# One-core fusion layer with routed experts: the choice of experts leaves head 9, the gate's first product goes out piece by piece, and blocks load x columns twice

## The chip, the cores and the metric

One core of a Trainium2 chip runs the whole kernel. The metric is the device time of one execution in microseconds (us). TensorE does the matrix products (PE in the rows; PEld is its weight load), VectorE is DVE, ScalarE is ACT, GpSimd is POOL, and SyncE (SP) issues most DMA.

## The reference

```python
def reference(x, txt, ...):                      # x [64, 3, 224, 224], txt [64, 77, 192]
    h = tokens of the 16x16 patches of x         # [64, 196, 192]
    h = concatenate([h, txt], axis=1)            # [64, 273, 192]
    h = h + attention(layernorm(h))              # 12 heads of 16; a token does not see itself, except token 0
    h = h + ffn(layernorm(h))
def ffn(x):
    logits = gelu(x @ w1 + b1) @ w2 + b2         # w1 [192, 96], w2 [96, 8]
    routing = softmax(logits)
    topv, topi = top_k(routing, 2)               # two of 8 experts for each token, weights to sum 1
    z = gelu(x @ down_w[e] + down_b[e])          # down_w [8, 192, 256]
    moe = sum over both e of weight * (z @ up_w[e])
    return layernorm(x + moe) * gamma + beta
```

All of it is float32.

## The kernel before

Five stages follow one another: `tokenize`, `attend`, `route`, `run_experts`, `combine`. The first lasts to about 350 us of the profiled execution, `attend` from there to 2348, `route` to 2474, the experts' blocks to 2968, `combine` to the end.

**attend** walks over 64 images with a pipeline of steps. In step s the front work is done for image s (normalised tokens turned, q, k, v made), the row maxima of image s-2, the scores, exponents and products with v of image s-3, and the projection of image s-4. A step has 12 "heads", h = 0 to 11, and every engine goes through them in the same order. In each head PE makes `a_st` (the scores of the core image), the units of `BEFORE[h]`, `a_sm` (the scores for the maxima), then the units of `AFTER[h]` and `ROUTING[h]`. PE writes `a_sm` of head h+1 only when DVE has reduced that of head h (`a_mx`, L1379), and `a_st` of head h+1 only when ACT has taken the exponent of head h (`a_p`, L1031). The units share four banks of PSUM (`a_work`) in turn.

Fused into these steps is the routing of eleven twelfths of the rows (33 pieces of 448 rows, in 11 groups of three). A piece is loaded in one step; in the next its statistics are made and ACT normalises it (heads 8 to 11); in the next (its *turn step*) PE turns it (units T0, T1 in head 1). The turn step of a group's third piece is the group's *window step*: there the three products with w1 (`H0`, `H1`, `H2`, L864) stand in head 9, ACT takes the gelu of each (L997), and the products with w2 (`L0`, `L1`) stand in heads 10 and 11. The step after it is the *choice step*, with `L2` in head 0; the one after that the *prefix step*. The choice of two experts is a list of 40 small DVE operations (generator `choose`, mostly L1239 and L1243 on 112x96 floats) that `route_part` advances a given number of times after each head. In the choice step and the steps 5 to 8 after the load of the window's last piece, POOL also scatters rows to their slots (L788): six indirect DMAs in a step with such work, in parts of 2, 3 and 1, placed by `scatter` between POOL's other work.

At the end of each step DVE splits q and k into three bf16 parts: L1170 after head 7, L1172 after head 8, L1174 after head 9; POOL makes the last part (L832) as soon as L1174 is done.

**run_experts** does 76 blocks of 512 rows. SP loads a block (`x_rows`, one DMA, 7 buffers); PE turns it into two windows of 128 columns, 0 to 127 and 64 to 191 (L2029); DVE cuts the high bits (`x_top`, L38), ACT copies them (`x_st`, L2084), DVE subtracts to get the low bits (L2136: one operation of 64x512, one of 64x1024); PE makes `x_hid` with five products per half of the hidden width (L2040), ACT the gelu (`x_z`, L2092); DVE and ACT split z again (`x_z_top` L38, `x_zl` L2147, `x_zh` L2098); PE makes `x_up`; ACT and DVE scale the results (`x_y`), POOL scatters them (L2015). ACT also copies the expert's stacked weights (`x_down`, 5 tiles of 256 columns, L2076). DVE's order in block b is: split x of b+1, split z of b, results of b-1.

Of the kernel before, what the change touches and what calls it, by code (L numbers as in the profile page):

```python
# [5 lines left out]
ALU = mybir.AluOpType  # L6
# [25 lines left out]
THIRD = 64  # L32
# [342 lines left out]
def attend(nc, ctx, sems, sb_const, kept, tokens, txt, w_qk, b_qk, w_v, b_v, scale, w_proj, b_proj, w1, b1, w2, b2,  # L375
# [165 lines left out]
    ROUTING = [["L2"], ["T0", "T1"], [], ["P"], [], [], [], [], [], ["H0", "H1", "H2"], ["L0"], ["L1"]]  # L541
# [20 lines left out]
    class Step:  # L562
# [56 lines left out]
    with nc.Block() as block:  # L619
# [92 lines left out]
        def _(pool):  # L712
# [80 lines left out]
            def step(st_):  # L793
# [16 lines left out]
                scatter(st_.s, 0, 2)  # L810
# [15 lines left out]
                scatter(st_.s, 2, 3)  # L826
# [14 lines left out]
        def _(pe):  # L841
            def unit(name, st_):
# [140 lines left out]
        def _(act):  # L983
            def unit(name, st_):
# [11 lines left out]
                elif kind == "H":  # L996
                    ins = nc.scalar.activation(xT[j][:, 0, :], wb[0:RH, 0:PIECE], ACT.Gelu, bias=b1_sb[:, 0:1])  # L997
# [76 lines left out]
        def _(dve):  # L1074
# [278 lines left out]
            def route_part(h, s):  # L1353
# [45 lines left out]

def expert_weights(nc, ctx, kept, down_w):  # L1400
# [7 lines left out]
    kept["down_st"] = sb("k_down_st", [128, NE, NL, DH], F32R)  # L1408
# [5 lines left out]
def route(nc, ctx, sems, sb_const, kept, mixed, w1, b1, w2, b2, down_w, down_b, up_w):  # L1414
# [113 lines left out]
    RAW_PARTS = [2, 2 + M2]  # L1528
# [6 lines left out]
    def weight_split(i):  # L1535
# [9 lines left out]
        high, low = stack_windows(raw_w, top, stack)  # L1545
# [7 lines left out]
    with nc.Block() as blk:  # L1553

        @blk.sync
        def _(sp):
# [23 lines left out]
            for j, start in enumerate(WINDOWS):  # L1580
                dma(raw_down[:, :, j, :], down_w[:, start:start + 128, :].rearrange("n p o -> p n o"), raw_in[1])
# [171 lines left out]
        def _(dve):  # L1753
# [151 lines left out]
            for stack in (w1_st[0:THIRD, NL - 1, :], kept["down_st"][0:THIRD, :, NL - 1, :]):  # L1905
# [33 lines left out]
def run_experts(nc, ctx, sems, sb_const, kept):  # L1939
# [22 lines left out]
    rows = [sb(f"x_rows{p}", [128, SLOTS, ROW]) for p in range(XB)]  # L1962
    down = [sb(f"x_down{p}", [128, NL, DH], F32R) for p in range(2)]
# [32 lines left out]
    with nc.Block() as blk:  # L1996

        @blk.sync
        def _(sp):
            for b in range(BLOCKS):  # L2000
# [5 lines left out]
                sp.dma_start(rows[b % XB][:].rearrange("p t e -> p (t e)"),  # L2006
# [438 lines left out]
```

## Time and profile before

| what | value |
|---|---|
| median of 3 runs | 3194.98 us (3189.41 to 3195.51) |
| time of the profiled execution | 3202.92 us |
| span in its trace | 3201.2 us |
| busy, share of the span | PE 84%, DVE 68%, ACT 57%, POOL 52% |
| mean granted TensorE clock | 0.912 |

The span runs from the first to the last instruction in the trace. Times in rows are us from its start unless marked ns. The busy shares are means over five stages with different limits, so the stages are read one by one below.

### The profile page before, as it was taken

The numbers are of one execution on the slowest core, as the hardware profiler recorded it, in microseconds if no ns is written. First come the engines' busy times: TensorE is split into PE (matmuls) and PEld (weight loads), VectorE is DVE, ScalarE is ACT, GpSimd is POOL, SyncE is SP. The second block draws the span as 40 slices with busy tenths as digits, with TensorE's granted clock in tenths as the row PEclk, the third lists the DMA queues.
The fourth block names the chain that finished last, engine by engine and source line by source line (L and its number), as shares of the span: only waits on it lengthen the run. The fifth ranks groups of instructions, "written<-read, shape, count | busy, mean of one in ns | idle before, by whom it ended". The sixth has DMA issues, their size and how long they took to land. (4 is left out here: it accounts for less than half of the span.)

```text
span 3201.2 us, 65230 instructions
## 1 busy us (share of the span) xinstructions
PE 2680.1 (84%) x22360; PEld 1896.8 (59%) x22360; DVE 2192.2 (68%) x4857; ACT 1813.3 (57%) x3711; POOL 1675.6 (52%) x2251
## 2 busy tenths in 40 slices
PE   3998489999999999999999999999941999999343
PEld 3888456655565656565655565655531888888111
DVE  2555567766677776767676767676645888888486
ACT  3655245545454655455555555555433888888475
POOL 0000345546575857575757676666435566666354
PEclk9999799989899999899999999999965999999676
DMA  6664476646464656565646566466354344443796
GB/s 148 173 172 104 63 75 77 82 60 92 71 98 69 98 72 101 65 101 73 97 72 93 79 91 87 84 83 80 53 137 116 116 132 132 127 133 111 213 286 188
DMA packets 328485, 344.40 MB, mean 108 GB/s; under 512 B 47028, under 2 KB 286856, under 8 KB 324584
## 3 DMA queue, kind: packets, MB, share of 16 engines
q1 hardware_dynamic: 297480, 271.70, 48.7%
q0 software_dynamic: 29568, 59.00, 6.2%
q10 hardware_dynamic: 1120, 9.63, 1.0%
q8 instruction: 180, 2.95, 0.4%
q14 instruction: 137, 1.12, 0.1%
HBM read 157.02 MB, written 101.82 MB: 81 GB/s over the span
## 5 line engine op out<-in xcount | busy, mean ns | idle before, releaser
L1379 DVE TENSOR_REDUCE a_mx<-a_sm 128x2 f32<-128x546 f32 x768 | 555.6, 723 | 336.7 <-PE a_sm L952 308.6
L1031 ACT ACTIVATE a_p<-a_st 128x546 f32<-128x546 f32 x768 | 477.3, 621 | 290.6 <-PE a_st L949 280.2
L949 PE MATMUL a_sm<-a_kst,a_qst 96*128 96x273 bf16 x1536 | 375.7, 296 | 101.6 <-DVE a_mx L1379 91.7
L2015 POOL DMA_INDIRECT results_scratch<-x_y,x_rows x304 | 293.6, 966 | 211.6 <-ACT x_y L2106 140.4
L754 POOL TENSOR_SCALAR_AFFINE_SELECT a_p<-a_p 128x508 f32<-128x508 f32 (+1 forms) x384 | 266.0, 717 | 159.3 <-ACT a_p L1031 158.2
L949 PE MATMUL a_st<-a_qst,a_kst 98*128 98x273 bf16 x1536 | 324.3, 294 | 15.3 <-ACT a_p L1031 10.6
L952 PE MATMUL a_sm<-neg_diag,ident_bf 128*128 128x128 bf16 x1536 | 319.8, 228 | 0.0
L788 POOL DMA_INDIRECT sorted_scratch<-g_x,g_slot_of x264 | 268.3, 1016 | 75.0 <-issue 72.8
L949 PEld LDWEIGHTS a_sm<-a_kst,a_qst 96*128 96x128 bf16 x1536 | 154.1, 100 | 243.0 <-DVE a_mx L1379 179.1
L832 POOL TENSOR_TENSOR a_parts<-a_qkr,a_parts 96x1092 bf16<-96x1092 f32 x64 | 144.8, 2262 | 196.0 <-DVE a_parts L1174 195.8
L927 PE MATMUL a_work<-a_p,a_vst 128*32 128x273 f32 x3072 | 230.6, 420 | 17.7 <-POOL a_pl L759 17.7
L207 PE MATMUL t_prod<-t_w,t_pixT 128*128 128x191 f32 x1176 | 214.0, 331 | 28.5 <-ACT t_pixT L303 12.0
L889 PE MATMUL a_work<-a_hn_st,a_w_st 128*96 128x274 f32 x1280 | 229.7, 313 | 7.5 <-POOL a_hn_st L799 7.5
L999 ACT COPY a_oT<-a_work 128x273 f32<-128x273 f32 x192 | 74.4, 388 | 250.6 <-PE a_work L931 250.6
L207 PEld LDWEIGHTS t_prod<-t_w,t_pixT 128*128 128x128 f32 x1176 | 192.8, 193 | 34.0 <-issue 22.1
L2310 PE MATMUL f_hb<-f_h,f_add_beta 113*112 113x384 f32 x156 | 83.3, 707 | 135.4 <-DVE f_y L2371 103.0
L2040 PE MATMUL x_hid<-x_st,x_down 128*128 128x512 f32 x760 | 195.3, 403 | 0.4 <-ACT x_z L2092 0.4
L889 PEld LDWEIGHTS a_work<-a_hn_st,a_w_st 128*96 128x96 f32 x1280 | 173.5, 172 | 14.1 <-issue 4.8
L713 POOL MEMSET a_mh<- 128x3 f32 x1 | 0.1, 107 | 345.0 <-POOLq L151 345.0
L799 POOL TENSOR_TENSOR a_hn_st<-a_hnT,a_hn_top 64x546 fp32r<-64x546 f32 x64 | 102.3, 1598 | 146.3 <-DVE a_hn_top L38 146.3
L949 PEld LDWEIGHTS a_st<-a_qst,a_kst 98*128 98x128 bf16 x1536 | 97.3, 101 | 116.9 <-issue 57.7
L952 PEld LDWEIGHTS a_sm<-neg_diag,ident_bf 128*128 128x128 bf16 x1536 | 155.9, 101 | 4.8
(307 smaller groups left out, 6646.3 us busy)
## 6 DMA issues: line engine op xcount, KB each, us to landing
a_qst<-a_parts SPq DMA_DIRECT2D x384, 102.4 KB
a_kst<-a_parts SPq DMA_DIRECT2D x384, 102.4 KB
t_pix<-x SPq DMA_DIRECT2D x42, 896.0 KB, 18.8
x_rows<-sorted_scratch SPq DMA_DIRECT2D x76, 416.0 KB, 3.4
f_r<-results_scratch SPq DMA_DIRECT2D x78, 336.0 KB, 7.7
f_h<-mixed_scratch SPq DMA_DIRECT2D x39, 336.0 KB, 5.9
out<-f_y SPq DMA_DIRECT2D x39, 336.0 KB, 4.1
mixed_scratch<-a_hr SPq DMA_DIRECT2D x64, 192.0 KB
```

The lines of the kernel that those rows point to most:

```text
L207: last = pe.matmul(prod[w % 2][0:R, 0:E - 1], pixT[w % 2][:, k, :], w_sb[:, k, :], start=(k == 0), stop=(k == CH - 1))
L754: nc.gpsimd.affine_select(out=own, in_=own, compare_op=ALU.not_equal, fill=0.0, base=-skip, pattern=[[0, HG], [-1, TP - skip]], channel_mu ...
L788: nc.gpsimd.indirect_dma_start(out=kept["sorted"][:, :], out_offset=bass.IndirectOffsetOnAxis(ap=slot[j][g % 2][:, c:c + 1], axis=0), in_= ...
L832: nc.gpsimd.tensor_tensor(parts[:, 2], qk_rest[:], parts[:, 1], ALU.subtract).then_inc(split, 1)
L889: last = pe.matmul(wb[0:96, 0:EVEN], w_st[:, i, j * 96:(j + 1) * 96], hn_st[:, moving, 0:EVEN], start=(i == 0), stop=(i == NL - 1))
L927: pe.matmul(wb[i * STRIP:(i + 1) * STRIP, 0:NT], v_st[r][:, t, HG * j + i, :], prob[j][:, i, t, :], start=(t == 0), stop=False)
L949: last = pe.matmul(bank[:, t, 0:NT], left[0:rows, h, TILES[t]], right[0:rows, h, 0:NT], start=True, stop=not mask)
L952: last = pe.matmul(bank[:, t, TILES[t]], ident_bf[:, :], neg_diag[:, 0 if t == 0 else 1, :], start=False, stop=True)
L1031: nc.scalar.activation(prob[h // HG][:, h % HG], st[:, :, 0:NT], ACT.Exp).then_inc(exp_done, 1)
L1379: nc.vector.tensor_reduce(mx[:, :, h], sm[:, :, 0:NT], AX.X, ALU.max).then_inc(max_done, 1)
L2015: nc.gpsimd.indirect_dma_start(out=kept["results"][:, :], out_offset=bass.IndirectOffsetOnAxis(ap=rows[b % XB][:, t, E:E + 1].bitcast(I32) ...
L2040: last = pe.matmul(hid[M2 * (b % 2) + m][:], down[b % 2][:, i, m * 128:(m + 1) * 128], x_st[b % 2][:, moving, :], start=(i == 0), stop=(i ...
```

## The change

1. `ROUTING`: head 9 holds one unit `H0` instead of three, and it is done in every turn step, for the piece turned there, gelu included. `L0` to `L2` stay.
2. The list of `advance` in the choice step changes: heads 3 and 4 take three operations each instead of two, head 9 none instead of two. That of the prefix step gets smaller numbers in heads 8 and 9.
3. `scatter` issues in parts of 3, 2 and 1 instead of 2, 3 and 1.
4. In the experts, the tile of loaded rows gets 64 more columns: a second DMA brings columns 128 to 207 (80 of them, the token's number and gate among them) behind columns 0 to 191, so columns 128 to 191 stand there twice. The second window is now columns 128 to 191 twice over, high bits in its first half, low bits in its second. The stacked weights have 4 tiles instead of 5; there are still five products. DVE's subtractions become 128x512 and 64x512. The weights' low rows are loaded and split to match.

```diff
-    ROUTING = [["L2"], ["T0", "T1"], [], ["P"], [], [], [], [], [], ["H0", "H1", "H2"], ["L0"], ["L1"]]
+    ROUTING = [["L2"], ["T0", "T1"], [], ["P"], [], [], [], [], [], ["H0"], ["L0"], ["L1"]]
...
-                scatter(st_.s, 0, 2)
+                scatter(st_.s, 0, 3)
...
-                scatter(st_.s, 2, 3)
+                scatter(st_.s, 3, 2)
...
                 elif kind == "H":
-                    n = G * WINDOW[st_.s] + j
-                    turned = Step(LOAD_STEP[n] + 2)
+                    n = TURN[st_.s]
...
-                    ins = nc.scalar.activation(xT[j][:, 0, :], wb[0:RH, 0:PIECE], ACT.Gelu, bias=b1_sb[:, 0:1])
+                    ins = nc.scalar.activation(xT[TURN[st_.s] % G][:, 0, :], wb[0:RH, 0:PIECE], ACT.Gelu, bias=b1_sb[:, 0:1])
...
                 if s in CHOICE:
-                    advance(CHOICE[s], [1, 2, 0, 2, 2, 2, 2, 2, 2, 2, 0, 2][h])
+                    advance(CHOICE[s], [1, 2, 0, 3, 3, 2, 2, 2, 2, 0, 0, 2][h])
                 if s in PREFIX:
-                    advance(PREFIX[s], [3, 3, 2, 2, 2, 2, 2, 2, 2, 2, 0, 0][h])
+                    advance(PREFIX[s], [3, 3, 2, 2, 2, 2, 2, 2, 1, 0, 0, 0][h])
...
+DOWN_TILES = 4
+DOWN_PRODUCTS = ((0, 0), (1, 0), (0, 1), (2, 2), (3, 2))
...
-                sp.dma_start(rows[b % XB][:].rearrange("p t e -> p (t e)"),
-                             kept["sorted"][bass.ds(first, BLOCK)].rearrange("(p t) e -> p (t e)", t=SLOTS)
-                             ).then_inc(loaded[b % XB], 16)
+                block = kept["sorted"][bass.ds(first, BLOCK)].rearrange("(p t) e -> p t e", t=SLOTS)
+                sp.dma_start(rows[b % XB][:, :, 0:E], block[:, :, 0:E]).then_inc(loaded[b % XB], 16)
+                sp.dma_start(rows[b % XB][:, :, E:ROW + THIRD], block[:, :, 128:ROW]).then_inc(loaded[b % XB], 16)
...
-                for part, j, window in ((slice(0, 128), 0, 0), (slice(THIRD, 128), 2, 1)):
+                for part, j, window in ((slice(0, 128), 0, 0), (slice(0, THIRD), 2, 1)):
                     last = nc.scalar.copy(x_st[b % 2][part, j, :], x_top[b % 2][part, window, :])
...
-                for part, j, windows in ((slice(THIRD, 128), slice(1, 2), slice(1, 2)),
-                                         (slice(0, THIRD), slice(1, 3), slice(0, 2))):
-                    last = nc.vector.tensor_tensor(x_st[p][part, j, :], turned[part, windows, :],
-                                                   x_top[p][part, windows, :], ALU.subtract)
+                for part, j, window in ((slice(0, 128), 1, 0), (slice(THIRD, 128), 2, 1)):
+                    last = nc.vector.tensor_tensor(x_st[p][part, j, :], turned[part, window, :],
+                                                   x_top[p][part, window, :], ALU.subtract)
```

The order of DVE in heads 8 and 9 of a choice step. `a_mx` is the reduction of a head, `g_first` and `g_own` are operations of the choice, `a_qkr` and `a_parts` the split of q and k. Before:

```order
L1379 TENSOR_REDUCE a_mx<-a_sm 128x2
L1172 TENSOR_TENSOR a_qkr<-a_qk,a_parts 96x1092
L1239 TENSOR_TENSOR g_own<-g_rest,g_top 112x96
L1239 TENSOR_TENSOR g_own<-g_own,g_order 112x96
L1151 TENSOR_TENSOR a_hr<-a_work,a_hr 128x384
L1379 TENSOR_REDUCE a_mx<-a_sm 128x2
L1121 TENSOR_REDUCE a_mxl<-a_work 128x1
L1174 CAST a_parts<-a_qkr 96x1092
L1243 TENSOR_REDUCE g_first<-g_own 112x12
L1239 TENSOR_TENSOR g_own<-g_own,g_first 112x96
L1379 TENSOR_REDUCE a_mx<-a_sm 128x2 x2
```

The same place in the change:

```order
L1378 TENSOR_REDUCE a_mx<-a_sm 128x2
L1171 TENSOR_TENSOR a_qkr<-a_qk,a_parts 96x1092
L1242 TENSOR_REDUCE g_first<-g_own 112x12
L1238 TENSOR_TENSOR g_own<-g_own,g_first 112x96
L1150 TENSOR_TENSOR a_hr<-a_work,a_hr 128x384
L1378 TENSOR_REDUCE a_mx<-a_sm 128x2
L1120 TENSOR_REDUCE a_mxl<-a_work 128x1
L1173 CAST a_parts<-a_qkr 96x1092
L1378 TENSOR_REDUCE a_mx<-a_sm 128x2 x2
```

Nothing of the choice stands behind the last cast of `a_parts` any more; the last two operations stand in head 8.

The order of ACT from head 9 to head 10 of a turn step whose piece is the first of its group; `a_p` is a head's exponent. Before:

```order
L1024 COPY a_vst<-a_work 128x24x16
L1031 ACTIVATE a_p<-a_st 128x546 x2
L999 COPY a_oT<-a_work 128x273
L1001 ACTIVATE a_pl<-a_work 128x273
L1031 ACTIVATE a_p<-a_st 128x546
```

The same place in the change:

```order
L1023 COPY a_vst<-a_work 128x24x16
L1030 ACTIVATE a_p<-a_st 128x546
L996 ACT_TABLE_LOAD
L996 ACTIVATE a_raw_qkv<-a_work,g_b 96x448
L1030 ACT_TABLE_LOAD
L1030 ACTIVATE a_p<-a_st 128x546
L998 COPY a_oT<-a_work 128x273
L1000 ACTIVATE a_pl<-a_work 128x273
L1030 ACTIVATE a_p<-a_st 128x546
```

Between the two exponents stand a gelu and two table loads; the whole program has 74 table loads instead of 30.

## Rows read from the trace of the kernel before

**Rows 1.** Windows over step 35 and step 37: us, busy (count) per engine, PEclk, DMA

```profile
1385.40:1413.00 27.60, 26.13 (x268) 16.90 (x264) 19.86 (x51) 15.93 (x35) 22.25 (x30) 1.00 0.67 94
...
1445.70:1480.30 34.60, 29.11 (x251) 18.44 (x252) 28.07 (x70) 16.64 (x36) 21.78 (x32) 0.89 0.52 82
```

**Rows 2.** Timeline, head 9 of choice step 37: start, us, engine, what [idle before <-releaser]

```profile
1469.10 2.94 DVE L1239 TENSOR_TENSOR g_own<-g_own,g_first 112x96 f32<-112x96 f32 x1
...
1468.91 2.26 POOL L832 TENSOR_TENSOR a_parts<-a_qkr,a_parts 96x1092 bf16<-96x1092 f32 x1 [3.47 <-DVE a_parts L1174]
...
1472.73 0.41 PE L949 MATMUL a_sm<-a_kst,a_qst 96*128 96x273 bf16 x1 [3.44 <-DVE a_mx L1379]
```

**Rows 3.** Tile g_own over the execution: duration ns min/median/max, first and last start

```profile
L1239 DVE TENSOR_TENSOR g_own<-g_own,g_first x22: 257/1254/2946, 682.0 to 2233.5; 112x96 f32<-112x96 f32 x22
```

**Rows 4.** Windows over the 11 stretches behind a choice step's head 9: columns as in 1

```profile
1472.70:1486.30 13.60, 13.56 (x81) 7.22 (x82) 7.82 (x22) 5.43 (x12) 2.33 (x4) 0.50 0.45 58
```

**Rows 5.** Windows from a_mx of head 10 to head 3's next: us, its busy, PEclk

```profile
1471.96:1488.26 16.30, 3.63 (x5) 0.58 0.43 55
1628.03:1641.80 13.77, 3.63 (x6) 0.69 0.53 64
1406.30:1417.06 10.76, 3.64 (x5) 1.00 1.09 134
```

**Rows 6.** Timeline of head 9 and 10 of window step 36, PE, then ACT

```profile
1430.29 1.74 PE L864 MATMUL a_work<-a_raw_qkv,g_w 96*96 96x448 f32 x4
...
1434.88 0.40 PE L949 MATMUL a_st<-a_qst,a_kst 98*128 98x273 bf16 x2
...
1432.07 0.63 ACT L997 ACTIVATE a_raw_qkv<-a_work,g_b 96x448 f32<-96x448 f32 x1 [1.62 <-PE a_work L864]
...
1435.73 1.28 ACT L1031 ACT_TABLE_LOAD   x1
```

**Rows 7.** Timeline of PE, heads 10 and 11 of turn step 34, head 10 of step 35

```profile
1376.51 1.13 PE L927 MATMUL a_work<-a_p,a_vst 128*32 128x273 f32 x16 [0.28 <-POOL a_pl L759]
...
1378.85 0.41 PE L949 MATMUL a_st<-a_qst,a_kst 98*128 98x273 bf16 x2
...
1404.08 1.13 PE L927 MATMUL a_work<-a_p,a_vst 128*32 128x273 f32 x16 [0.96 <-POOL a_pl L759]
```

**Rows 8.** Timeline of DVE, choice step 37, head 4

```profile
1455.01 0.37 DVE L1239 TENSOR_TENSOR g_routing<-g_routing,g_rtotal 112x96 f32<-112x96 f32 x1
```

**Rows 9.** Timeline of one block of the experts, DVE and ACT

```profile
2745.01 1.21 DVE L38 TENSOR_SCALAR x_top<-x_turned 128x1024 uint32<-128x1024 uint32 x1
2746.25 1.92 DVE L2136 TENSOR_TENSOR x_st<-x_turned,x_top 64x512 fp32r<-64x512 f32 x2
2748.83 0.70 DVE L38 TENSOR_SCALAR x_z_top<-x_z 128x1024 uint32<-128x1024 uint32 x1 [0.65 <-ACT x_z L2092]
2749.56 1.22 DVE L2147 TENSOR_TENSOR x_zl<-x_z,x_z_top 128x1024 fp32r<-128x1024 f32 x1
2751.35 1.21 DVE L38 TENSOR_SCALAR x_top<-x_turned 128x1024 uint32<-128x1024 uint32 x1
...
2746.25 1.25 ACT L2084 CAST x_st<-x_top 128x512 fp32r<-128x512 f32 x2 [0.83 <-DVE x_top L38]
2747.53 1.27 ACT L2092 ACTIVATE x_z<-x_hid,k_downb 128x512 f32<-128x512 f32 x2
```

**Rows 10.** Groups by form and waits, 50 blocks of experts (2551 to 2868 us)

```profile
L2136 DVE TENSOR_TENSOR x_st<-x_turned,x_top 64x512 fp32r<-64x512 f32 x50 | 34.7, 695 | 1.7
...
PE x_turned L2029 <- DVE x_st L2136: 15.6, 50, 0.3
```

**Rows 11.** DMA queues: packets, MB, share of 16 engines; the 50 blocks, then 1300 to 1700

```profile
q1 hardware_dynamic: 7200, 21.30, 23.3%
q0 software_dynamic: 9590, 19.67, 17.6%
...
q1 hardware_dynamic: 48599, 27.48, 53.5%
```

More of the change, by code:

```diff
@@ L865, in unit @@
                 elif kind == "L":
-                    window = Step(WINDOW_STEP[(CHOICE if j == 2 else WINDOW)[st_.s]] + 2)
-                    pe.wait_ge(work_free[window.bank(f"H{j}")], window.turns(f"H{j}") + 1)
+                    hidden = Step(LOAD_STEP[G * (CHOICE if j == 2 else WINDOW)[st_.s] + j] + 2)
+                    pe.wait_ge(work_free[hidden.bank("H0")], hidden.turns("H0") + 1)
                     for t in range(TT):
@@ L1544, in weight_split @@
         top = w_top[i % 2][:, 0:2 * size].rearrange("p (a o) -> p a o", a=2)
-        high, low = stack_windows(raw_w, top, stack)
+        if which == 0:
+            high, low = stack_windows(raw_w, top, stack)
+        else:
+            high = [(stack[:, 0], top[:, 0]), (stack[:, 2], top[:, 1])]
+            low = [(stack[:, 1], raw_w[:, 0], top[:, 0]), (stack[0:THIRD, 3], raw_w[0:THIRD, 1], top[0:THIRD, 1])]
         return which, raw_w, top, high, low
@@ L1579, in _ @@
             load(1)
-            for j, start in enumerate(WINDOWS):
-                dma(raw_down[:, :, j, :], down_w[:, start:start + 128, :].rearrange("n p o -> p n o"), raw_in[1])
+            dma(raw_down[:, :, 0, :], down_w[:, 0:128, :].rearrange("n p o -> p n o"), raw_in[1])
+            for first in (0, THIRD):
+                dma(raw_down[first:first + THIRD, :, 1, :], down_w[:, 128:E, :].rearrange("n p o -> p n o"), raw_in[1])
             for m in range(M2):
@@ L1903, in table @@
                 assert at[0] == TABLE_OPS
[L1905 removed]
+            for stack in (w1_st[0:THIRD, NL - 1, :], kept["down_st"][THIRD:128, :, 3, :]):
                 nc.vector.memset(stack.bitcast(F32), 0.0).then_inc(zeros, 1)
@@ L1960, in ps @@
         return ctx.enter_context(nc.psum_tensor(name, shape, F32))
-    rows = [sb(f"x_rows{p}", [128, SLOTS, ROW]) for p in range(XB)]
-    down = [sb(f"x_down{p}", [128, NL, DH], F32R) for p in range(2)]
+    rows = [sb(f"x_rows{p}", [128, SLOTS, ROW + THIRD]) for p in range(XB)]
+    down = [sb(f"x_down{p}", [128, DOWN_TILES, DH], F32R) for p in range(2)]
     x_top = [sb(f"x_top{p}", [128, 2, N]) for p in range(2)]
@@ L2024, in turn @@
             def turn(b):
-                pe.wait_ge(loaded[b % XB], 16 * (b // XB + 1))
+                pe.wait_ge(loaded[b % XB], 32 * (b // XB + 1))
                 wait(pe, x_low_ready, b)
-                for w, start in enumerate(WINDOWS):
-                    for t in range(SLOTS):
-                        last = pe.transpose(turned[:, w, t * 128:(t + 1) * 128], rows[b % XB][:, t, start:start + 128],
-                                            ident[:])
+                for t in range(SLOTS):
+                    pe.transpose(turned[:, 0, t * 128:(t + 1) * 128], rows[b % XB][:, t, 0:128], ident[:])
+                for t in range(SLOTS):
+                    last = pe.transpose(turned[:, 1, t * 128:(t + 1) * 128], rows[b % XB][:, t, 128:256], ident[:])
                 last.then_inc(turned_ready, 1)
@@ L2038, in hide @@
                     wait(pe, z_ready, M2 * (b - 2) + m + 1)
-                    for i, moving in enumerate(MOVING):
-                        last = pe.matmul(hid[M2 * (b % 2) + m][:], down[b % 2][:, i, m * 128:(m + 1) * 128],
-                                         x_st[b % 2][:, moving, :], start=(i == 0), stop=(i == NL - 1))
+                    for i, (tile, moving) in enumerate(DOWN_PRODUCTS):
+                        last = pe.matmul(hid[M2 * (b % 2) + m][:], down[b % 2][:, tile, m * 128:(m + 1) * 128],
+                                         x_st[b % 2][:, moving, :], start=(i == 0), stop=(i == len(DOWN_PRODUCTS) - 1))
                     last.then_inc(hid_ready, 1)
```

14 lines of the change are left out of this document (7 added, 7 removed).

## The prediction

> **What bounds the kernel now.** The page comes first: PE is busy for 84% of the span, so the question in each stage is what keeps PE from its next product. A table of windows by step answers it for `attend`, where the three parts of the change on routing lie. Step 35, which scatters and makes a piece's statistics but chooses nothing, takes 27.60 us with PE busy for 26.13 at the full clock (granted 1.00, 2.4 GHz); choice step 37 takes 34.60 us with PE busy for 29.11, DVE busy for 28.07 and a mean granted clock of 0.89 [rows 1]. So an ordinary step is PE's, a choice step is not.
>
> The timeline of head 9 of step 37 tells where it breaks [rows 2]. DVE's last operation of the choice there, `g_own<-g_own,g_first`, reads two tiles of SBUF and takes 2.94 us. It starts 0.19 us after POOL's L832 (2.26 us) and ends 0.87 us after it. PE, which needs the reduction queued behind it, stands idle for 3.44 us. The same operation stands 22 times in the execution, at least 0.257 us long, with a middle of 1.254 us between two kinds, up to 2.946 us [rows 3]: twice per group, the first in head 6, where it is short, the second in head 9, long each of 11 times. Directly behind that idle time the granted clock is 0.50 (1.2 GHz) for 13.60 us, with PE busy for 13.56 of them [rows 4]. Eleven stretches of this kind are in the trace, one behind each choice step's head 9, seven of 13.6 us and four of 10.2. What they cost is read from the distance between PE-bound reductions: head 10 to head 3 of the next step takes 16.30 us behind a choice step (like it seven), 13.77 in step 42 (like it four), and 10.76 in step 35 [rows 5].
>
> In `run_experts` a block takes 6.34 us (2745.01 to 2751.35), and the timeline shows a ring that closes in DVE and ACT with gaps of 0.03 us: `x_top` 1.21, the two copies on ACT 1.25, the gelu 1.27, `x_z_top` 0.70, `x_zl` 1.22, the results, the next `x_top` [rows 9]. DVE's subtractions L2136 (1.92 us) run beside the two ACT members and end 0.66 us before DVE needs to go on, at the wait of 0.65 us on the gelu [rows 9].
>
> **The change part by part**
>
> 1. *The last two operations of the choice leave head 9.* The stalled one falls from 2.94 to 0.26 us, the floor of its own row [rows 3]: 2.68 x 11 = **-29.5 us**. Who queues behind it is the reduction of head 9, then `a_sm` on PE; all of it was on the path.
>
> 2. *The clock.* Without 3.44 us of idle PE I expect no half clock there. The eleven distances of head 10 to head 3 are (7 x 16.30 + 4 x 13.77) / 11 = 15.4 us at most, 4.6 over the undisturbed 10.76 [rows 5]. The ten operations of the choice that stay in those heads are DVE's and partly hidden; I give them 0.9. (4.6 - 0.9) x 11 = **-41 us**. Bounds: 0 if the clock falls as before, -51 if those ten cost nothing.
>
> 3. *Heads 3 and 4 get three operations.* DVE is late there, so what is put in is paid: at the 0.26 us of the short ones [rows 3], or a little more, I take 0.6 for the two, x 11 = **+6 us**. One of its neighbours took 0.37 us beside POOL's work instead of the short operations' 0.26 [rows 8]; a whole POOL instruction waited out, as with L832, would be worse.
> The Trainium skill says in *GPSIMD Engine Reference*, § Specifications, that GpSimd and VectorE share their SBUF interfaces and contend when a DVE instruction has two SBUF inputs. Rows 2 show it. By that rule the moved operations can be caught by POOL's other work in heads 3 and 4 as well, where rows 8 show 0.11 us; the sum would then lose more of part 1.
>
> 4. *H0 in each turn step.* A window step's three products take 4.59 us (1430.29 to 1434.88), 1.53 each [rows 6]. Two per group leave the window step and come back one each in two turn steps: -33.7 + 33.7 = 0 on PE. They also fill PE's wait for POOL's mask, 0.28 us in a step like 34 and 0.96 in one like 35 [rows 7]: about -7 us over 22 steps.
> ACT pays two table loads of 1.28 us for each moved gelu: 44 x 1.28 = 56 us [rows 6]. The first load lies ahead of the wait on the product (the gelu waited 1.62 us for PE, after its load) and costs nothing. The second stands between gelu and the exponent of head 10, which PE needs for `a_st` of head 11. From the end of H0, ACT needs 0.63 + 1.28 + 0.63 = 2.54 us; PE needs up to 0.40 for `a_st` of head 10 and 2.34 from the products with v to `a_st` of head 11 (1376.51 to 1378.85) [rows 6, 7], 2.74 at most. So it just fits; in the nine turn steps where ACT also normalises a row tile in head 9 I take it to be late by 0.5, and elsewhere a little by the semaphores' delay: +7 us. Sum **0**; bounds -7 and +56.
>
> 5. *Scatters 3, 2, 1.* The third one moves from before POOL's second mask to before its first. The second mask released PE 0.96 us late in step 35 [rows 7]; about ten steps are like it and are not helped by H0. The exponents end soon after, so I take 0.4: **-4 us**, bounds 0 and -10. The queue it is moved ahead of, POOL's first mask, feeds products that come over 2 us later.
>
> 6. *The experts' blocks.* The subtraction of 64x1024 becomes 128x512, at the price of the form of 512 columns, 0.695 us [rows 10]; L2136 as a whole falls from 1.92 to about 1.4. It is not in the ring; its slack grows from 0.66 to about 1.2 us. PE waits for it 0.3 us per block [rows 10], but PE starting sooner only waits longer later, because the ring is what paces. ACT's weight copy loses 256 of 1280 columns, and waits for `x_top` behind it anyway (0.83 us) [rows 9]. **0 us.** Bounds: -0.3 x 76 = -23, if PE and not the ring paced.
> The cover on the other side is DMA. A block was 128 packets of rows; it will be 512 of 768 B and 512 of 320 B. Now q1 takes 23.3% and q0 17.6% of 16 engines over 317 us, that is 23.6 and 17.8 engine-us per block. In `attend`, where q1's packets are small, one took 0.535 x 6400 / 48599 = 0.070 us [rows 11]. 1024 x 0.070 + 17.8 = 90 engine-us, or 5.6 us on 16 engines, under the ring's 6.34 but near. The wait is hidden by seven buffers.
>
> 7. *The prefix step* changes nothing: of 40 operations 21 are done before it, and the remaining 19 ended in head 8 with the old numbers too.
>
> Sum: -29.5 - 41 + 6 + 0 - 4 + 0 = **-68.5 us**. The profiled execution took 3202.92 (span 3201.2); it would take 3134. The median lies 7.9 lower, so the forecast is **3126 us**.
>
> **The rivals**
>
> - *The clock falls all the same* (12%). For it: choice steps stay the thinnest for PE, and three operations in heads 3 and 4 open new gaps. Against: the long half-clock stretch begins each time just behind the 3.44 us. Part 2 is then 0: 3195 - 27.5 = 3167.
> - *PE paces the experts* (10%). For it: PE is the busiest engine there, with one gap of 0.3 us. Against: the ring's 0.03 us gaps. 3126 - 23 = 3103.
> - *The second table load is exposed* (8%). For it: 2.54 against 2.74 us or less leaves no room. Each of 44 loads on the path: +56, 3182.
> The Trainium skill gives in *ScalarE: Activation LUTs*, § What ACT_TABLE_LOAD costs, about 1380 ns of drain on top of the 1283 ns. The trace does not show it ahead of the load: from the `a_st` that follows the last product (1434.88) to the load (1435.73) are 0.85 us, and the last gelu fills 0.63 of them; what lies behind the load no row here shows. By that rule 44 switches would cost 117 us of ACT instead of 56, and this rival would end near 3240.
> - *Slower: DMA becomes the experts' bound* (5%). The place is the load of a block, `x_rows`; it decides once a packet takes over (101.4 - 17.8) / 1024 = 0.082 us on average, and it eats the whole gain from 0.096. Nearest rows: 0.070 us for small packets; against it speaks that. At 0.11 us a block takes (112.6 + 17.8) / 16 = 8.15 us, +1.8 x 76 = +138: 3264.
> The Trainium skill says in *DMA: Bandwidth & Descriptors*, § Specifications, that a transfer under 512 B is not at line rate, because of a read-modify-write; the 320 B rows are such.
> - *The move misses its aim* (3%): another operation is caught by L832, and the stall stays: 3195 - 5 = 3190.
>
> **How the numbers follow.** The forecast has 62%. The range runs from 3090 (the forecast with the experts' 23 us and the ten hidden operations' 10) to 3170 (clock rival included); it leaves out the exposed loads, the DMA bound and the miss. A measurement of this kernel can tell about 0.2%, 6 us. Slower than that: the DMA rival, 0.05 with some of a harsher table load; the same: 0.03, the missed aim; faster: 0.92.
>
> **What would show it.** `g_own<-g_own,g_first` at 0.3 us or less all 22 times; granted clock 1.00 behind head 9 of the choice steps; choice steps near 30 us; window steps near 29.5 and turn steps 1.3 to 2 longer; 74 table loads, with PE's wait for `a_p` under 0.7 us in head 11 of turn steps; blocks still at 6.34 us, with a longer wait of `x_z_top` on the gelu. Wrong: half clock in the choice steps, blocks shorter than 6.3 us, or PE waiting for `x_rows`.

## The result, and the profile after

| what | before | after |
|---|---|---|
| median of 4 runs each, on one chip | 3195.24 us (3189.41 to 3201.03) | 3120.56 us (3115.04 to 3126.13) |
| ratio, with its 95% interval | | 0.9766 (0.9739 to 0.9794) |
| profiled execution, its span | 3202.92, 3201.2 | 3116.56, 3114.8 |
| busy share: PE, DVE, ACT, POOL | 84, 68, 57, 52% | 84, 69, 59, 53% |
| mean granted TensorE clock | 0.912 | 0.937 |

The change saves 74.7 us between the medians. Between the two profiled executions it is 86.4, since the one of before lay 7.7 above its median and the one of after lies 4.0 below its own.

Where it went is read from two tiles that stand in every block of work: the reductions `a_mx` (768 of them, first and last start) bracket `attend`, and `x_top` (76) brackets the experts. Of before:

```profile
L1379 DVE TENSOR_REDUCE a_mx<-a_sm x768: 682/728/731, 395.7 to 2312.8; 128x2 f32<-128x546 f32 x192
...
L38 DVE TENSOR_SCALAR x_top<-x_turned x76: 1209/1214/1225, 2478.9 to 2954.4; 128x1024 uint32<-128x1024 uint32 x76
```

and of after (the lines of the new file stand one less in `attend`, seven or eight more in the experts):

```profile
L1378 DVE TENSOR_REDUCE a_mx<-a_sm x768: 682/728/731, 392.5 to 2236.8; 128x2 f32<-128x546 f32 x192
...
L38 DVE TENSOR_SCALAR x_top<-x_turned x76: 1212/1215/1225, 2402.0 to 2868.2; 128x1024 uint32<-128x1024 uint32 x76
```

`attend` gives 1917.1 - 1844.3 = 72.8 us, the experts 475.5 - 466.2 = 9.3. These brackets are used for the experiments below too.

**The choice step.** The tile g_own, as in [rows 3]: the stalled operation now takes its floor 22 times of 22.

```profile
L1238 DVE TENSOR_TENSOR g_own<-g_own,g_first x22: 258/259/260, 676.8 to 2159.0; 112x96 f32<-112x96 f32 x22
```

Head 9 of step 37, against [rows 2]: DVE has the sum of the projection and two reductions there and no operation of the choice, POOL's L832 meets none, and PE waits 0.22 us for the reduction instead of 3.44.

```profile
1424.39 0.73 DVE L1378 TENSOR_REDUCE a_mx<-a_sm 128x2 f32<-128x546 f32 x1
1425.04 0.43 DVE L1120 TENSOR_REDUCE a_mxl<-a_work 128x1 f32<-128x273 f32 x1
1425.61 0.72 DVE L1173 CAST a_parts<-a_qkr 96x1092 bf16<-96x1092 f32 x1
1426.26 0.72 DVE L1378 TENSOR_REDUCE a_mx<-a_sm 128x2 f32<-128x546 f32 x1
...
1426.42 2.25 POOL L832 TENSOR_TENSOR a_parts<-a_qkr,a_parts 96x1092 bf16<-96x1092 f32 x1 [4.68 <-DVE a_parts L1173]
...
1427.03 0.29 PE L948 MATMUL a_sm<-a_kst,a_qst 96*128 96x273 bf16 x1 [0.22 <-DVE a_mx L1378]
```

Windows of after, columns as in [rows 1]: step 32 and step 37 (choice), step 36 (window), step 34 (turn); then, as in [rows 5], from `a_mx` of head 10 to that of head 3 behind choice step 32 and behind step 35.

```profile
1250.32:1280.75 30.43, 27.10 (x269) 17.12 (x267) 25.07 (x66) 16.19 (x37) 20.96 (x30) 1.00 0.57 87
1396.48:1429.99 33.51, 29.84 (x269) 18.11 (x267) 25.49 (x67) 16.32 (x37) 20.73 (x30) 0.90 0.51 81
...
1366.77:1396.48 29.71, 29.20 (x286) 19.19 (x284) 19.26 (x46) 17.96 (x36) 20.48 (x31) 1.00 0.78 105
1311.41:1339.68 28.27, 27.67 (x270) 17.60 (x268) 18.50 (x38) 17.94 (x36) 19.90 (x30) 1.00 0.69 100
...
1277.02:1288.87 11.85, 10.85 (x113) 6.76 (x112) 10.41 (x27) 7.88 (x18) 7.57 (x11) 1.00 1.05 107
1363.50:1374.12 10.62, 10.52 (x110) 6.53 (x109) 6.39 (x16) 8.02 (x18) 8.52 (x11) 1.00 1.23 125
```

Of the eleven long half-clock stretches [rows 4] none is left. From `a_mx` of head 10 to that of head 3 the eleven choice steps took 15.2 us on average before and take 11.7 now. In step 37 the mean is still 0.90: that is another, shorter stretch, at heads 0 to 2. Five choice steps have such a one, of 3.4 to 6.8 us; before six had one, of 3.4 to 13.6.

**Waits of PE in `attend`**, before and then after (us in total, times, longest):

```profile
PE a_work L927 <- POOL a_pl L759: 17.7, 21, 2.5
PE a_st L949 <- ACT a_p L1031: 10.6, 31, 0.7
```

```profile
PE a_st L948 <- ACT a_p L1030: 15.5, 41, 0.7
PE a_work L926 <- POOL a_pl L759: 5.7, 4, 1.9
```

The waits for POOL's mask lose 12 us, and those for the exponent gain 5; which part of the change does what is read from the experiments.

**The experts.** A block takes 6.23 us (the two `x_top`), against 6.34 in [rows 9]. ACT's two copies take 1.14 us instead of 1.25: the second starts 0.1 us before the first ends. The gelu behind them starts 0.09 us before the copies end, where it started 0.03 us after them [rows 9]; so `x_z_top` comes 3.58 us after `x_top` instead of 3.82. Half of that is lost again: from `x_z_top` to the next `x_top` it is 2.65 us instead of 2.52, since the results (`x_y`) now start 0.03 us after `x_zl` ends, and started 0.08 us before its end. What holds them up is not shown.

```profile
2662.73 1.22 DVE L38 TENSOR_SCALAR x_top<-x_turned 128x1024 uint32<-128x1024 uint32 x1
2663.98 1.40 DVE L2143 TENSOR_TENSOR x_st<-x_turned,x_top 128x512 fp32r<-128x512 f32 x2
2666.31 0.69 DVE L38 TENSOR_SCALAR x_z_top<-x_z 128x1024 uint32<-128x1024 uint32 x1 [0.93 <-ACT x_z L2100]
2667.04 1.23 DVE L2154 TENSOR_TENSOR x_zl<-x_z,x_z_top 128x1024 fp32r<-128x1024 f32 x1
2668.30 0.74 DVE L2162 TENSOR_SCALAR x_y<-x_up,x_rows 128x192 f32<-128x192 f32 x2
2668.96 1.22 DVE L38 TENSOR_SCALAR x_top<-x_turned 128x1024 uint32<-128x1024 uint32 x1
...
2663.98 1.14 ACT L2092 CAST x_st<-x_top 128x512 fp32r<-128x512 f32 x2 [1.17 <-DVE x_top L38]
2665.03 1.25 ACT L2100 ACTIVATE x_z<-x_hid,k_downb 128x512 f32<-128x512 f32 x2
```

DMA over 50 blocks (2472.5 to 2783 us), as in [rows 11]; `x_rows` comes in two transfers, which land in 3.6 and 3.7 us.

```profile
q1 hardware_dynamic: 52746, 27.84, 35.5%
```

### The profile page after: what moved, and what is told of

Read it like the earlier page. It is cut to its first block and busy times, and to the rows that moved or that the text cites. A ratio compares the mean times of both kernels' runs of the same rounds, so it can differ in the third digit from the quotient of the medians.

```text
span 3114.8 us, 65487 instructions
## 1 busy us (share of the span) xinstructions
PE 2620.1 (84%) x22360; PEld 1866.6 (60%) x22360; DVE 2140.0 (69%) x4857; ACT 1823.3 (59%) x3739; POOL 1646.3 (53%) x2251
## 3 DMA queue, kind: packets, MB, share of 16 engines
q8 instruction: 180, 2.95, 0.5%
q14 instruction: 139, 1.14, 0.1%
## 5 line engine op out<-in xcount | busy, mean ns | idle before, releaser
L948 PE MATMUL a_sm<-a_kst,a_qst 96*128 96x273 bf16 x1536 | 362.8, 288 | 92.1 <-DVE a_mx L1378 84.2
L948 PE MATMUL a_st<-a_qst,a_kst 98*128 98x273 bf16 x1536 | 313.4, 286 | 19.6 <-ACT a_p L1030 15.5
L951 PE MATMUL a_sm<-neg_diag,ident_bf 128*128 128x128 bf16 x1536 | 309.7, 222 | 0.0
L754 POOL TENSOR_SCALAR_AFFINE_SELECT a_p<-a_p 128x508 f32<-128x508 f32 (+1 forms) x384 | 248.5, 672 | 113.1 <-ACT a_p L1030 112.0
L788 POOL DMA_INDIRECT sorted_scratch<-g_x,g_slot_of x264 | 261.9, 992 | 73.4 <-issue 67.6
L832 POOL TENSOR_TENSOR a_parts<-a_qkr,a_parts 96x1092 bf16<-96x1092 f32 x64 | 144.7, 2261 | 259.2 <-DVE a_parts L1173 259.1
L926 PE MATMUL a_work<-a_p,a_vst 128*32 128x273 f32 x3072 | 221.4, 406 | 5.9 <-POOL a_pl L759 5.7
```

The costliest lines, as they stand in the source:

```text
L754: nc.gpsimd.affine_select(out=own, in_=own, compare_op=ALU.not_equal, fill=0.0, base=-skip, pattern=[[0, HG], [-1, TP - skip]], channel_mu ...
L788: nc.gpsimd.indirect_dma_start(out=kept["sorted"][:, :], out_offset=bass.IndirectOffsetOnAxis(ap=slot[j][g % 2][:, c:c + 1], axis=0), in_= ...
L832: nc.gpsimd.tensor_tensor(parts[:, 2], qk_rest[:], parts[:, 1], ALU.subtract).then_inc(split, 1)
L926: pe.matmul(wb[i * STRIP:(i + 1) * STRIP, 0:NT], v_st[r][:, t, HG * j + i, :], prob[j][:, i, t, :], start=(t == 0), stop=False)
L948: last = pe.matmul(bank[:, t, 0:NT], left[0:rows, h, TILES[t]], right[0:rows, h, 0:NT], start=True, stop=not mask)
L951: last = pe.matmul(bank[:, t, TILES[t]], ident_bf[:, :], neg_diag[:, 0 if t == 0 else 1, :], start=False, stop=True)
```

## The experiments

Eleven kernels. Each comes with its ratio to the kernel before, timed beside it on the same chip. What the changed kernel and one built on it differ by is worked out from the two ratios, each with its interval of some 6 to 9 us either way, so small differences are read from the brackets and rows.

### The four parts of the change, each alone

Kernel before, the two lists of numbers alone:

```
-                    advance(CHOICE[s], [1, 2, 0, 2, 2, 2, 2, 2, 2, 2, 0, 2][h])
+                    advance(CHOICE[s], [1, 2, 0, 3, 3, 2, 2, 2, 2, 0, 0, 2][h])
-                    advance(PREFIX[s], [3, 3, 2, 2, 2, 2, 2, 2, 2, 2, 0, 0][h])
+                    advance(PREFIX[s], [3, 3, 2, 2, 2, 2, 2, 2, 1, 0, 0, 0][h])
```

> The kernel before with the two advance lists alone (choice step [1,2,0,3,3,2,2,2,2,0,0,2], prefix step [3,3,2,2,2,2,2,2,1,0,0,0]). Theory (the stalled last choice operation holds up head 9's steps, and the half-clock stretch behind it comes from TensorE's idle time): both go, 29.5 + 41 less 6 for head 3, so some 60 us less than the kernel before, near 3135; head 9 of a choice step 5.1 -> 1.9 us, no half-clock stretch behind it. Rival 1 (the clock falls all the same): only the stall goes, some 25 us less, near 3170, and the half-clock stretches stay. Rival 2 (the whole gain of the change lies in its other parts): within 5 us of the kernel before.

Kernel before, the gate products alone (the edits of the change in `ROUTING`, `has`, L859 to L867 and L997):

```
-    ROUTING = [["L2"], ["T0", "T1"], [], ["P"], [], [], [], [], [], ["H0", "H1", "H2"], ["L0"], ["L1"]]
+    ROUTING = [["L2"], ["T0", "T1"], [], ["P"], [], [], [], [], [], ["H0"], ["L0"], ["L1"]]
```

> The kernel before with the gate products alone: H0 of each piece in the step in which it is turned. Theory (window steps win what turn steps lose): within 6 us of the kernel before, window steps some 3 us shorter, turn steps 1.3 longer; the second pair of table loads in a turn step beside ACT's own work. Rival (the attend stage's gain of 76 us rests on this part too, since window steps became 3 us shorter): 20 us or more less. Rival (the second table load is exposed in full, 22 times 1.3 us each way): 20 us or more longer.

Kernel before, the experts' part alone (the edits of the change from `DOWN_TILES` on):

```
-                for part, j, window in ((slice(0, 128), 0, 0), (slice(THIRD, 128), 2, 1)):
+                for part, j, window in ((slice(0, 128), 0, 0), (slice(0, THIRD), 2, 1)):
```

> The kernel before with the experts' part alone (columns loaded twice, four tiles of down weights). Theory formed on the profiles of both kernels: ACT's second copy now starts at partition 0 and overlaps the first one's end, so a block takes 6.22 us instead of 6.34, some 9 us less in all, near 3186. The prediction's own: the ring is not touched, 0. Rival (the DMA traffic in short packets bites): longer than the kernel before.

Kernel before, the scatters alone:

```
-                scatter(st_.s, 0, 2)
+                scatter(st_.s, 0, 3)
...
-                scatter(st_.s, 2, 3)
+                scatter(st_.s, 3, 2)
```

> The kernel before with the scatters issued as 3, 2, 1 alone. Theory: head 2 of the prefix steps loses the wait on the mask, 0 to 10 us less, taken as 4. Rival: the third scatter only waits elsewhere, within 2 us of the kernel before.

| part alone | ratio (95%) | us, from the ratio | `attend`, bracket | experts, bracket |
|---|---|---|---|---|
| lists of the choice | 0.9850 (0.9830 to 0.9869) | -48 | -56.2 | -0.1 |
| gate products | 1.0014 (1.0004 to 1.0024) | +4 | -4.4 | 0.0 |
| experts | 0.9958 (0.9944 to 0.9973) | -13 | -7.8 | -9.1 |
| scatters | 0.9978 (0.9966 to 0.9991) | -7 | -15.4 | 0.0 |

The lists carry most of it: 48 us, which neither rival (25, or 5) gives. It is less than the 60 expected. Ten of the eleven long half-clock stretches are gone in this run; behind the last choice step one of 13.7 us is left (2182.3 to 2195.9). It starts 6 us behind head 9, and no wait of PE in between is over 1.01 us, so what brings it is open. The gate products bring nothing and cost a little: their window step is 29.71 us long as in the changed kernel, where it was 32.70 (1409.72 to 1442.42), and the turn steps pay it back. The sum of the four is 64 us against 75 for the whole, within the intervals. The brackets of one profiled execution scatter by some 8 us in `attend` (the experts' part does not touch it): in its execution three of the long half-clock stretches are 6.8 us long, and in that of before none is shorter than 10.2.

PE's waits for the mask in `attend`, 17.7 us before and 5.7 in the changed kernel, with the gate products alone and then with the scatters alone:

```profile
PE a_work L926 <- POOL a_pl L759: 14.0, 12, 2.5
```

```profile
PE a_work L927 <- POOL a_pl L759: 6.4, 3, 3.5
```

So it is mainly the earlier scatter that takes these waits away (11.3 us of 12), and the gate products add little to it.

### Is it the meeting with L832, or the number of operations?

Kernel before, with its own lists: as many operations in head 9, but placed ahead of the last cast.

```
+                    if h == 9:
+                        route_part(h, st_.s)
...
-                    route_part(h, st_.s)
+                    if h != 9:
+                        route_part(h, st_.s)
```

> The kernel before, with the two choice operations of head 9 placed ahead of that head's last cast in VectorE's order instead of behind it. There are as many of them in head 9 as before. Theory (the second one is slow because it meets POOL's operation of that moment, line 832; what it holds up decides): g_own<-g_own,g_first 0.3 us or less, head 9 of a choice step well below 5.1 us, and the half-clock stretch behind it gone in most of the 11 steps: 40 to 60 us less than the kernel before. Rival (two operations more on VectorE in head 9 are too many wherever they stand): within 15 us of the kernel before.

Measured: 0.9798 (0.9772 to 0.9825), 65 us less than the kernel before. Step 37, head 9, DVE and POOL:

```profile
1427.37 0.32 DVE L1243 TENSOR_REDUCE g_first<-g_own 112x12 f32<-112x96 f32 x1
1427.73 0.26 DVE L1239 TENSOR_TENSOR g_own<-g_own,g_first 112x96 f32<-112x96 f32 x1
1427.91 0.72 DVE L1174 CAST a_parts<-a_qkr 96x1092 bf16<-96x1092 f32 x1
1428.54 0.72 DVE L1379 TENSOR_REDUCE a_mx<-a_sm 128x2 f32<-128x546 f32 x1
...
1428.71 2.25 POOL L832 TENSOR_TENSOR a_parts<-a_qkr,a_parts 96x1092 bf16<-96x1092 f32 x1 [3.99 <-DVE a_parts L1174]
```

The same operation in the same head takes 0.26 us as soon as it does not meet L832, and the long half-clock stretch behind it is gone in all 11 steps (in two of them one of 3.4 us follows some 7 us later). POOL starts L832 when the cast ends, so whatever stands behind the cast meets it. One line moved does what the two lists do, and some more: the operations stay out of head 3, where `g_routing<-g_routing,g_rtotal` meets other work of POOL (below).

### Does idle time alone bring the half clock?

The changed kernel, with one more operation on DVE in head 9 of each choice step. It reads a constant and its result is used by nothing.

```
+                if s in CHOICE and h == 9:
+                    nc.vector.tensor_reduce(pause[:, s:s + 1],
+                                            ident[:].unsqueeze(1).to_broadcast([128, 20, 128]), AX.XY, ALU.max)
```

> The changed kernel, with one VectorE operation of about 2.7 us (a maximum over a constant tile, its result read by nothing) put into head 9 of each of the 11 choice steps, ahead of that head's work; nothing of the choice is in head 9. Theory (an idle TensorE there is what brings the half clock, whatever holds VectorE up): head 9 some 2.5 us longer, and half-clock stretches behind it as in the kernel before; 11 x (2.5 + 3.7), some 60 to 70 us more than the changed kernel, about 3185. Rival (the half clock came from something else that the change removed): only the pause, 11 x 2.5, some 28 us more, near 3148, with the clock at 1.00 behind it.

Measured: 0.9960 (0.9942 to 0.9977); the changed kernel's 0.9766 and this lie 62 us apart, the bracket of `attend` 61.9. The pause, PE's wait behind it, and windows of 3 of the stretches that follow (columns as in [rows 1]):

```profile
1460.15 2.81 DVE L1365 TENSOR_REDUCE g_pause<-ident 128x1 f32<-128x2560 f32 x1
...
1463.65 0.33 PE L949 MATMUL a_sm<-a_kst,a_qst 96*128 96x273 bf16 x1 [2.95 <-DVE a_mx L1382]
...
1922.01 0.29 PE L949 MATMUL a_sm<-a_kst,a_qst 96*128 96x273 bf16 x1 [1.37 <-DVE a_mx L1382]
```

```profile
846.10:859.60 13.50, 13.17 (x79) 6.83 (x80) 7.05 (x19) 5.09 (x11) 3.09 (x6) 0.50 0.61 69
...
1153.30:1166.80 13.50, 13.50 (x81) 7.15 (x82) 7.82 (x22) 5.37 (x12) 2.75 (x5) 0.50 0.54 65
...
1463.90:1470.50 6.60, 6.60 (x32) 4.00 (x31) 3.90 (x11) 2.79 (x6) 1.05 (x3) 0.50 1.07 125
```

Nine of eleven steps have their half clock (6.6 to 13.5 us) back, with nothing of the choice in head 9. The two without it, steps 52 and 57, are turn steps too: the gate product stands in the pause there, and PE waits 1.37 us (the row at 1922.01) instead of 2.95; only a stretch of 3.4 us follows, 6 us later. So for these long stretches it is PE's idle time, and not what DVE does in it, that the clock answers to. The rival's 28 us are ruled out. How long a stretch becomes is not settled by the idle time alone: the last run below leaves PE idle for 3.0 to 3.6 us in head 3, and the stretches there are 3.4 to 6.8 us long.

### Why are the experts' blocks shorter?

The changed kernel, the second window's halves swapped: ACT's second copy starts at partition 64, DVE's second subtraction at 0.

```
-                for part, j, window in ((slice(0, 128), 0, 0), (slice(0, THIRD), 2, 1)):
+                for part, j, window in ((slice(0, 128), 0, 0), (slice(THIRD, 128), 2, 1)):
...
-                for part, j, window in ((slice(0, 128), 1, 0), (slice(THIRD, 128), 2, 1)):
+                for part, j, window in ((slice(0, 128), 1, 0), (slice(0, THIRD), 2, 1)):
```

> The changed kernel with the two halves of the experts' second window swapped: ACT's second copy starts at partition 64 as in the kernel before, VectorE's subtraction at partition 0. Theory (two ACT copies run into each other by 0.1 us only if the second starts at partition 0): a block takes 6.34 us again, 77 x 0.12, some 9 us more than the changed kernel, near 3130. Rival (the shorter block comes from the new order of the tiles or the four weight tiles): block still 6.22, within 3 us.

Measured: 0.9792 (0.9763 to 0.9821), 8 us over the changed kernel's ratio, not told apart by the times alone. The rows tell it:

```profile
2670.02 1.21 DVE L38 TENSOR_SCALAR x_top<-x_turned 128x1024 uint32<-128x1024 uint32 x1
2671.26 1.28 DVE L2143 TENSOR_TENSOR x_st<-x_turned,x_top 128x512 fp32r<-128x512 f32 x2
...
2676.36 1.21 DVE L38 TENSOR_SCALAR x_top<-x_turned 128x1024 uint32<-128x1024 uint32 x1
...
2671.26 1.25 ACT L2092 CAST x_st<-x_top 128x512 fp32r<-128x512 f32 x2 [1.04 <-DVE x_top L38]
```

The block is 6.34 us again, ACT's pair 1.25 and now it is DVE's pair that shrinks, from 1.40 to 1.28 us. In these two kernels the first member of each pair starts at partition 0, and on both engines the pair overlaps by 0.1 us if the second starts at 0 too, and does not if it starts at 64. A start at partition 0 as such does not explain it. In the kernel before DVE's first subtraction starts at 64 and its second, of 64x1024, at 0, and they do not overlap: 0.695 us [rows 10] and 1.216 us make 1.91 of the pair's 1.92 [rows 9].

```profile
L2136 DVE TENSOR_TENSOR x_st<-x_turned,x_top 64x1024 fp32r<-64x1024 f32 x51 | 62.0, 1216 | 0.7
```

What fits every pair here is that two members overlap where both start at the same partition; a pair that starts twice at 64 was not run. ACT's copies are in the ring, DVE's subtractions are not. The new order of the tiles, which this kernel keeps, is not the cause.

### Towards a better version

The changed kernel, with the extra operations of heads 3 and 4 in head 6, where DVE has time:

```
-                    advance(CHOICE[s], [1, 2, 0, 3, 3, 2, 2, 2, 2, 0, 0, 2][h])
+                    advance(CHOICE[s], [1, 2, 0, 2, 2, 2, 4, 2, 2, 0, 0, 2][h])
```

> The changed kernel with the choice operations that head 3 gained put into head 6 (choice step [1,2,0,2,2,2,4,2,2,0,0,2]). Theory (the third operation in head 3 meets POOL's pass there and holds VectorE up by 1.1 us a choice step, head 6 has room for two more): 8 to 12 us less than the changed kernel, near 3110. Rival (head 6 turns into the bound by as much): within 4 us of it.

Measured: 0.9744 (0.9721 to 0.9766), median 3117.11 us. `attend` is 9.4 us shorter by its bracket, 7 us come out by the ratios: the best kernel here, but not told apart from the changed one. What it mends is shown by the tile g_routing, in the changed kernel and then in this one:

```profile
L1238 DVE TENSOR_TENSOR g_routing<-g_routing,g_rtotal x11: 257/1065/1828, 670.6 to 2144.3; 112x96 f32<-112x96 f32 x11
```

```profile
L1238 DVE TENSOR_TENSOR g_routing<-g_routing,g_rtotal x11: 213/371/543, 676.7 to 2140.2; 112x96 f32<-112x96 f32 x11
```

In the changed kernel it meets POOL's L772 in head 3 and ends 0.11 us after it (step 37):

```profile
1409.49 1.07 DVE L1238 TENSOR_TENSOR g_routing<-g_routing,g_rtotal 112x96 f32<-112x96 f32 x1
...
1409.41 1.04 POOL L772 TENSOR_TENSOR k_scale<-g_veps,a_mh 112x4 f32<-112x4 f32 x1
```

Part of the gain is given back: short half-clock stretches at heads 0 to 2 stand in 8 choice steps instead of 5. Two more edits of the changed kernel put the gate product in head 7, the second with head 6's list as well:

```
-    ROUTING = [["L2"], ["T0", "T1"], [], ["P"], [], [], [], [], [], ["H0"], ["L0"], ["L1"]]
+    ROUTING = [["L2"], ["T0", "T1"], [], ["P"], [], [], [], ["H0"], [], [], ["L0"], ["L1"]]
```

> The changed kernel with the gate product H0 and its gelu in head 7 of the turn steps instead of head 9. Theory (in head 9 the second table load of the turn step meets ACT's normalising there, which makes head 10 some 0.5 us longer in the turn steps that have it; head 7 has ACT time left): 3 to 8 us less than the changed kernel, near 3115. Rival (head 7 and 8 have less room on ACT than head 9, the load stands before the exponents that PE needs): 5 to 20 us more than the changed kernel.

> The changed kernel with both: the choice operations of head 3 in head 6 (as e8_head6), and H0 in head 7 (as e9_h7). Theory (the two add up): e8's 4 to 7 us and whatever e9 gives, near 3108. Rival (head 6 with two choice operations more and head 7 with the gelu stand in each other's way, in the turn steps that are choice steps): no better than e8 alone, 3117.

Measured: 0.9854 (0.9833 to 0.9874), 28 us over the changed kernel, and 0.9796 (0.9769 to 0.9823), 10 over it. Both theories missed; the rival of the first had the direction, but 20 us at most. PE's waits for the exponent in `attend` double, which is 14 of the 28 us, and ACT's rows of turn step 34 show why: in head 7 the gelu waits 0.57 us for the product behind the first load, against the 1.62 of [rows 6], since that load starts late; all of the second load then stands before the exponent, which PE waits for.

```profile
PE a_st L948 <- ACT a_p L1030: 29.6, 63, 0.7
```

```profile
1342.68 0.63 ACT L996 ACTIVATE a_w_top<-a_work,g_b 96x448 f32<-96x448 f32 x1 [0.57 <-PE a_work L863]
1343.33 1.28 ACT L1030 ACT_TABLE_LOAD   x1
1344.62 0.63 ACT L1030 ACTIVATE a_p<-a_st 128x546 f32<-128x546 f32 x1
...
1345.30 0.41 PE L948 MATMUL a_st<-a_qst,a_kst 98*128 98x273 bf16 x2 [0.59 <-ACT a_p L1030]
```

Another 10 us stand around the start of the choice steps, from head 11 of the step before to head 2: ten of the eleven have a half-clock stretch at heads 0 to 2 now, 51 us in all against 24 in the changed kernel. What brings them is not shown.

The last one also moved the two choice operations of head 1:

```
-                    advance(CHOICE[s], [1, 2, 0, 3, 3, 2, 2, 2, 2, 0, 0, 2][h])
+                    advance(CHOICE[s], [1, 0, 0, 2, 3, 2, 5, 2, 2, 0, 0, 2][h])
```

> The changed kernel with the two choice operations of head 1 moved behind it as well (choice step [1,0,0,2,3,2,5,2,2,0,0,2]). In e8_head6 they stand in VectorE's queue in head 1 ahead of the reduction that TensorE's last rows wait for (0.32 + 0.26 us), and half-clock stretches at heads 0 to 2 remain in 8 of 11 choice steps, where head 2 takes 5.0 instead of 3.6 us. Theory (that wait helps to bring them): 11 x 0.6 and up to 8 x 1.4 less, 5 to 18 us under the changed kernel's e8 version, near 3105. Rival (the thin part is the end of the window step and head 0, not head 1): the stretches stay, 0 to 6 us less than e8, near 3115.

Measured: 0.9885 (0.9865 to 0.9905), 38 us over the changed kernel. It was wrong by a consumer that I had not looked at: between the second and the third DVE operation of the choice stands an exponent on ACT (L1051), whose place in ACT's own order did not move. ACT, and the whole head behind it, waits for DVE there (engine ACT's waits in this kernel, then the row in step 37; in the changed kernel the operation has no idle time before it):

```profile
ACT g_routing L1051 <- DVE g_routing L1238: 46.0, 11, 4.5
```

```profile
1427.61 0.28 ACT L1051 ACTIVATE g_routing<-g_routing 112x96 f32<-112x96 f32 x1 [4.19 <-DVE g_routing L1238]
```

Whether the short stretches at heads 0 to 2 hang on head 1 stays open: this run put a larger wait in their place. PE is idle there for 3.0 to 3.6 us in each of the eleven choice steps, and in each a half-clock stretch starts in head 3.

## Why the prediction was right, step by step

The forecast was 3126 us, measured were 3120.56; the difference of -69 against -75 (-83 to -66 by the interval) hides terms that were off in both directions. That the two numbers lie 6 us apart is in part luck: heads 3 and 4 and the gate products cost some 13 us more than forecast, the experts and the scatters brought some 12 us more.

1. *The last two operations leave head 9* (-29.5): right, 2.94 to 0.26 us in eight of the eleven steps and 2.25 to 0.26 in three; head 9 as a whole, from `a_mx` to `a_mx`, is 31.5 us shorter over the eleven. Placing them ahead of the cast shows that the meeting was the cause and not their number.
2. *The clock* (-41): right. From head 10 to head 3 the average of the eleven was 15.2 us (the prediction took 15.4 as the most) and became 11.7 (11.85 and 11.44 in steps 32 and 37), where the term expected 10.76 + 0.9 = 11.7; that is 38.6 us. The pause experiment shows the cause. The rival that the clock falls all the same is out for these stretches in the changed kernel; five of the short ones at heads 0 to 2, which the prediction did not speak of, remain, and their cause is open.
3. *Heads 3 and 4* (+6): too small. One of the operations in head 3 takes 1.06 us in the middle, where it took 0.37 before and 0.26 was counted; head 3 of step 37 lasts 3.7 us here and 2.5 in the version with head 6. Over the eleven choice steps head 3 is 12.0 us longer than before and head 4 2.6 us, so +14.6. The list's part alone brought 48 us by the ratio, not 60; this is some 7 of the missing 12, and the half-clock stretch left behind its last choice step is 3 more.
The Trainium skill's *GPSIMD Engine Reference*, § Specifications, says that VectorE with two SBUF inputs contends with GpSimd; by that rule moved operations can be caught in heads 3 and 4. The trace agrees, with 1.07 beside L772's 1.04 us. The prediction knew the rule, but took its price from the one mild row it had [rows 8].
4. *H0 per turn step* (0): near as a sum. The window step lost 2.99 us (3.06 forecast); turn step 34 gained 1.37; the exponent waits gained 5 (7 forecast). The mask waits lost only 3.7 us with this part alone, where 7 were forecast. The part alone costs +4 (1 to 8). That the second load fits in head 9 and not everywhere is shown by moving it: in head 7 the waits for the exponent double.
The Trainium skill's *ScalarE: Activation LUTs*, § What ACT_TABLE_LOAD costs, gives some 1380 ns of drain besides the load. The trace does not show it in this place (the run with H0 in head 7, rows above): the gelu ends at 1343.31, the load starts at 1343.33, ends at 1344.61, and the exponent starts at 1344.62.
5. *Scatters* (-4): -7 (-11 to -3). The term took the mask's wait as helped in about ten steps by 0.4 us each; with the scatters alone all but 3 of the 21 waits are gone, 11.3 us.
6. *The experts* (0): wrong, -9 by the bracket and -13 (-18 to -9) by the ratio. The ring was named rightly; what was missed is that ACT's pair of copies is one of its members and changed its partitions. The argument speaks of DVE's subtractions and of ACT's weight copy, and not of ACT's second copy, whose shape is the same. DVE's subtractions shrank to 1.40 us as said, and that brought nothing: `x_z_top` waits 0.93 us per block for the gelu instead of 0.65. The rival that PE paces is out: a block gains 0.12 us and not 0.3, and loses it again when ACT's second copy is put back to partition 64, though DVE's pair is shorter there and PE's waits of 0.2 us for it are gone.
The cover by DMA held with more room than I gave it: 52746 packets took 35.5% of 16 engines for 310.5 us, 0.033 us each, half of the 0.070 taken from `attend`. The Trainium skill's *DMA: Bandwidth & Descriptors*, § Specifications, gives 512 B as the least transfer for line rate. Here half of the packets are rows of 320 B; whether they run below it no row here tells apart, and they land in 3.7 us, with no wait of PE for them in the 50 blocks.
7. *The prefix step*: as forecast nothing. Of the 19 operations left for it 18 fall in heads 0 to 7 and one in head 8 by either list.

## What to carry to other kernels

A small operation that stalls can be cured by standing on the other side of the instruction that wakes its neighbour: look at what starts the operation it meets, before moving work to other stages. When a slot in a hand-written order is moved, follow the chain through every engine: the operations behind it may have a consumer with a fixed place on another engine, and that one then waits with everything behind it. In a ring, a member whose shape stays but whose partitions change has changed.

## What was not expected of the hardware

- Two instructions that follow each other on ACT or DVE overlap by 0.1 us if both start at partition 0 (1.14 us for two copies of 0.62, 1.28 for two subtractions of about 0.68), and do not if the first starts at 0 and the second at 64 (1.25 and 1.40), nor, on DVE, if the first starts at 64 and the second at 0 (1.92 for 0.695 and 1.216). At 76 blocks it is worth 9 us.
- A DVE operation with two inputs in SBUF was held until POOL's ended, or longer, in both places read here: 0.26 us alone, 1.07 beside L772 of 1.04, 2.94 (2.25 in three of eleven steps) beside L832 of 2.26 [rows 2]. Beside the scatters (L788) the same form takes 0.26 us. The `a_mx` reduction of 0.72, which reads PSUM, runs beside L832 unharmed (1426.26 in the changed kernel).
- Idle time of PE is paid twice. The pause made head 9 of step 37 longer by 2.72 us (`a_mx` 1458.29 to 1462.88, against 1424.39 to 1426.26), and by 28 us over the eleven steps, less in the two where the gate product stands in it. The way from head 10 to head 3, with the half clock in it, grew by 29 us over the eleven, 2.6 us each. These two make 57 of the 62 us; most of the rest stands at heads 11 to 2, where that execution has more half clock.
